# Last adapter's input side in another PSUM bank, its base products ahead of their place, and the third group's places behind the first expert tile

### What does this kernel compute?

```python
# x: 8 sequences x 256 tokens x 256 channels, float32
x = x + ffn0(cond0(x))                  # layer 0: adapter + layernorm, ternary FFN with a depthwise conv
def cond1(x):                           # layer 1's adapter: one weight set per sequence
    z = relu(x @ Wd + bd)               # 256 -> 128
    y = x + z @ Wu + bu                 # 128 -> 256: residual, product, bias
    return layernorm(y) * g + b
def ffn1(xf):                           # 16 experts, 4 per token, chosen in 2 of 4 groups
    combine = route(xf @ router.T)      # sigmoid, group ranks, top 4, weights
    return sum(combine[:, e:e+1] * ((silu(xf @ gate[e].T) * (xf @ up[e].T)) @ down[e].T)
               for e in range(16))
x = x + ffn1(cond1(x))
```

### What does the change do?

The last sequence's transposed input and its hidden product go to `p_pair[1]` in place of `p_a`, so that `p_a` holds only its output; its residual and bias products (`adapter1_base`) are issued one half before and one half after its hidden product, and its two up products (`adapter1_up`) one before and one after the logits of sequence 6. Two `keep_clock` matmuls stand ahead of its transposes. The third group's places go to `p_c` in place of `p_pair[1]` and stand behind the first expert tile's step in place of ahead of it, and the 14 and 6 `keep_clock` matmuls around them become 16 ahead of the first tile. `x_by_width(1)` waits for the adapter's relu and no longer for the third group's destinations. On VectorE `adapter1_stats` of the last sequence stands behind `group_ranks(2)`.

```diff
@@ -339,13 +339,16 @@
         def p_ad(b):
             return p_c if b == 1 else p_a
 
+        def p_ad1_in(b):
+            return p_pair[1] if b == NB - 1 else p_c
+
         def p_ad1(b):
             return p_a if b == NB - 1 else p_c
 
         def places_bank(h):
             if h < EARLY_GROUPS - 1:
                 return p_tok
-            return p_pair[1] if h == EARLY_GROUPS else p_a
+            return p_c if h == EARLY_GROUPS else p_a
 
         block = ctx.enter_context(nc.Block())
 
@@ -681,11 +684,10 @@
                 elif b < NB - 1:
                     pe.wait_ge(s_lg, b)
                 else:
-                    pe.wait_ge(s_deq, NB)
-                    pe.wait_ge(s_dest, EARLY_GROUPS)
+                    pe.wait_ge(s_silu, NP * NB)
                 for k in range(DK):
                     for j in range(TB):
-                        ins = pe.transpose(p_ad1(b)[:, k * S + j * P:k * S + (j + 1) * P],
+                        ins = pe.transpose(p_ad1_in(b)[:, k * S + j * P:k * S + (j + 1) * P],
                                            xs[:, TB * b + j, k * P:(k + 1) * P], ident[:])
                 ins.then_inc(s_x1T, 1)
 
@@ -693,28 +695,42 @@
                 pe.wait_ge(s_x1Te, b + 1)
                 pe.wait_ge(s_p1[b % 2], N_P1 * seq(b))
                 for k in range(DK):
-                    ins = pe.matmul(p_ad1(b)[:, 0:S], wdn[b % 2][:, k, :], x1T[:, k, :], start=k == 0, stop=k == DK - 1)
+                    ins = pe.matmul(p_ad1_in(b)[:, 0:S], wdn[b % 2][:, k, :], x1T[:, k, :], start=k == 0, stop=k == DK - 1)
                 ins.then_inc(s_zk, 1)
 
-            def adapter1_out(b):
-
-                pe.wait_ge(s_zr, b + 1)
+            def adapter1_base(b, j):
                 if b < PE_BIAS:
                     pe.wait_ge(s_x1b, b + 1)
+                    pe.matmul(p_ad1(b)[:, j * D:(j + 1) * D], ident[:], x1b[:, j, :], start=True, stop=False)
+                else:
+                    pe.wait_ge(s_p1[b % 2], N_P1 * seq(b))
+                    if b == NB - 1:
+                        pe.wait_ge(s_deq, NB)
+                        pe.wait_ge(s_dest, EARLY_GROUPS)
+                    pe.matmul(p_ad1(b)[:, j * D:(j + 1) * D], ident[:], xs[:, TB * b + j, :],
+                              start=j == 0 or b < NB - 1, stop=False, skip_group_check=b == NB - 1 and j == 1)
+                    pe.matmul(p_ad1(b)[:, j * D:(j + 1) * D], ones[0:1, :], bup[b % 2][0:1, :], start=False, stop=False,
+                              skip_group_check=b == NB - 1 and j == 1)
+
+            def adapter1_up(b, j):
+                pe.wait_ge(s_zr, b + 1)
+                ins = pe.matmul(p_ad1(b)[:, j * D:(j + 1) * D], zk[:, j * P:(j + 1) * P], wup[b % 2][:],
+                                start=False, stop=True, skip_group_check=b == NB - 1 and j == 1)
+                if j == TB - 1:
+                    ins.then_inc(s_yk, 1)
+
+            def adapter1_out(b):
+
+                pe.wait_ge(s_zr, b + 1)
                 for j in range(TB):
-                    if b < PE_BIAS:
-                        pe.matmul(p_ad1(b)[:, j * D:(j + 1) * D], ident[:], x1b[:, j, :], start=True, stop=False)
-                    else:
-                        pe.matmul(p_ad1(b)[:, j * D:(j + 1) * D], ident[:], xs[:, TB * b + j, :], start=True, stop=False)
-                        pe.matmul(p_ad1(b)[:, j * D:(j + 1) * D], ones[0:1, :], bup[b % 2][0:1, :], start=False, stop=False)
-                    ins = pe.matmul(p_ad1(b)[:, j * D:(j + 1) * D], zk[:, j * P:(j + 1) * P], wup[b % 2][:],
-                                    start=False, stop=True)
-                ins.then_inc(s_yk, 1)
+                    adapter1_base(b, j)
+                    adapter1_up(b, j)
 
             def normed_by_width(b):
                 pe.wait_ge(s_xf, b + 1)
                 if b == NB - 1:
                     pe.wait_ge(s_lg, b)
+                    pe.wait_ge(s_dest, EARLY_GROUPS + 1)
                 for k in range(DK):
                     for j in range(TB):
                         ins = pe.transpose(p_c[:, k * S + j * P:k * S + (j + 1) * P], xf[:, j, k * P:(k + 1) * P], ident[:])
@@ -740,7 +756,7 @@
                     pe.wait_ge(s_x1, TB * p_tok_use["sequence"] + 1)
                     p_tok_use["places"] = h + 1
                 elif h == EARLY_GROUPS:
-                    pe.wait_ge(s_silu, NP * NB)
+                    pe.wait_ge(s_lg, NB - 1)
                 else:
                     pe.wait_ge(s_deq, NB)
                     if h >= EARLY_GROUPS:
@@ -817,11 +833,15 @@
             ffn_out(NB - 1, 0)
             adapter1_out(NB - 2)
             ffn_out(NB - 1, 1)
+            keep_clock(p_tok[:, 512:1024], 2)
             adapter1_in(NB - 1)
+            adapter1_base(NB - 1, 0)
             adapter1_hidden(NB - 1)
+            adapter1_base(NB - 1, 1)
             normed_by_width(NB - 2)
+            adapter1_up(NB - 1, 0)
             logits(NB - 2)
-            adapter1_out(NB - 1)
+            adapter1_up(NB - 1, 1)
             tile_expert = {}
 
             def experts(first):
@@ -831,7 +851,7 @@
             def x_by_width(n):
                 wait_loaded(pe, n)
                 if n == 1:
-                    pe.wait_ge(s_dest, EARLY_GROUPS + 1)
+                    pe.wait_ge(s_zr, NB)
                 if n >= 2:
                     pe.wait_ge(e_xTc, n - 1)
                 for k in range(DK):
@@ -873,9 +893,7 @@
                 pe.wait_ge(s_ew, 2 * (NB - 4) * 16)
                 pe.wait_ge(s_table, 1)
                 experts(0)
-                keep_clock(p_pair[0][:, :], 14)
-                places(2)
-                keep_clock(p_pair[0][:, :], 6)
+                keep_clock(p_tok[:, 512:1024], 16)
                 pe.wait_ge(s_dest, EARLY_GROUPS)
                 pe.wait_ge(s_x1, TB * NB)
                 x_by_width(0)
@@ -909,6 +927,7 @@
 
             start_experts()
             steps(0, 1)
+            places(2)
             normed_by_width(NB - 1)
             steps(1, 3)
             logits(NB - 1)
@@ -1023,11 +1042,11 @@
 
             def adapter1_x(b):
                 act.wait_ge(s_x1T, b + 1)
-                copy(x1T[:].rearrange("p k t -> p (k t)"), p_ad1(b)[:, :]).then_inc(s_x1Te, 1)
+                copy(x1T[:].rearrange("p k t -> p (k t)"), p_ad1_in(b)[:, :]).then_inc(s_x1Te, 1)
 
             def adapter1_relu(b):
                 act.wait_ge(s_zk, b + 1)
-                act.activation(zk[:], p_ad1(b)[:, 0:S], ACT.Relu, bias=bdn[b % 2][:, 0:1]).then_inc(s_zr, 1)
+                act.activation(zk[:], p_ad1_in(b)[:, 0:S], ACT.Relu, bias=bdn[b % 2][:, 0:1]).then_inc(s_zr, 1)
 
             def normed_by_width(b):
                 act.wait_ge(s_xfT, b + 1)
@@ -1559,8 +1578,8 @@
             adapter1_norm(NB - 2)
             keep_logits(NB - 2)
             group_sums(2)
+            group_ranks(2)
             adapter1_stats(NB - 1)
-            group_ranks(2)
             top_experts(2)
             choices(2)
             weights(2)
```

More of the change, by code:

```diff
@@ L695, in adapter1_hidden @@
                 for k in range(DK):
-                    ins = pe.matmul(p_ad1(b)[:, 0:S], wdn[b % 2][:, k, :], x1T[:, k, :], start=k == 0, stop=k == DK - 1)
+                    ins = pe.matmul(p_ad1_in(b)[:, 0:S], wdn[b % 2][:, k, :], x1T[:, k, :], start=k == 0, stop=k == DK - 1)
                 ins.then_inc(s_zk, 1)
+            def adapter1_base(b, j):
+                if b < PE_BIAS:
+                    pe.wait_ge(s_x1b, b + 1)
+                    pe.matmul(p_ad1(b)[:, j * D:(j + 1) * D], ident[:], x1b[:, j, :], start=True, stop=False)
[8 more added lines that the diff above has]
+                              skip_group_check=b == NB - 1 and j == 1)
@@ L699, in adapter1_out @@
+            def adapter1_up(b, j):
[4 more added lines that the diff above has]
+                    ins.then_inc(s_yk, 1)
             def adapter1_out(b):
                 pe.wait_ge(s_zr, b + 1)
-                if b < PE_BIAS:
-                    pe.wait_ge(s_x1b, b + 1)
```

### What does the profiler show before the change?

How to read it: one execution, slowest core, us unless ns; L and a number is a source line. 1 busy time by engine, 2 the same in 40 slices (tenths; PEclk the granted TensorE clock), 3 DMA queues, 4 the chain that set the end, 5 groups by cost and what they waited for, 6 DMA issues and landing times.

```text
span 369.1 us, 7448 instructions
## 1 busy us (share of the span) xinstructions
PE 330.7 (90%) x1906; PEld 249.6 (68%) x1906; DVE 271.6 (74%) x887; ACT 206.5 (56%) x421; POOL 176.7 (48%) x220
## 2 busy tenths in 40 slices
PE   8977798999996939979887978999999999999994
PEld 3543676868685738866554466878888888888841
DVE  1489899999999999899952655783456556555596
ACT  1558778778789736994554057555544444443301
POOL 4510001212121038786774157777777777655630
PEclk9988999999999976999995698999999999999999
DMA  6635367757554006273272635898855554679696
GB/s 218 206 89 91 110 135 251 219 103 240 145 202 72 0 8 137 88 149 111 91 154 71 189 96 139 213 236 237 277 185 153 170 150 134 193 216 365 238 358 227
DMA packets 56119, 61.53 MB, mean 167 GB/s; under 512 B 10754, under 2 KB 51213, under 8 KB 56080
## 3 DMA queue, kind: packets, MB, share of 16 engines
q1 hardware_dynamic: 47440, 41.83, 43.4%
q0 software_dynamic: 6864, 16.86, 13.0%
q10 hardware_dynamic: 1776, 2.38, 1.9%
HBM read 39.85 MB, written 23.15 MB: 171 GB/s over the span
## 4 chain that ended last, share of the span: by engine, by line
PE 50%; DVE 32%; issue 7%; POOL 5%; ACT 4%; DVEq 0%; ACTq 0%; POOLq 0%
PE p_tok L847 18%; PE p_tok L869 9%; PE p_pair L838 5%; DVE cb L1255 4%; PE p_tok L571 3%; POOL sent L527 3%; DVE cb L1260 2%; DVE gb L1244 2%; DVE q L1269 2%; DVE ya L1208 2%; DVE ya L1204 2%; DVE yk L1204 2%; DVE bn_c L1196 1%; DVE bn_a L1196 1%; DVE q L1229 1%
## 5 line engine op out<-in xcount | busy, mean ns | idle before, releaser
L847 PE MATMUL p_tok<-gate_up,x1T 128*128 x316 | 82.2, 383 | 0.0
L527 POOL DMA_INDIRECT sent<-rows,dest x64 | 63.9, 998 | 29.0 <-issue 18.0
L1478 DVE SCALAR_TENSOR_TENSOR ya<-zk,act,p_tok 128x128 f32<-128x128 f32 x79 | 27.4, 347 | 52.9 <-ACT zk L1060 51.7
L847 PEld LDWEIGHTS p_tok<-gate_up,x1T 128*128 128x128 f32 x316 | 54.6, 193 | 4.2
L935 ACT ACTIVATE x1T<-p_pair 128x256 f32<-128x256 f32 x79 | 30.2, 383 | 39.4 <-PE p_pair L838 39.4
L869 PE MATMUL p_tok<-down,za 128*128 x158 | 48.4, 388 | 0.0
L1060 ACT ACTIVATE zk<-p_tok 128x128 f32<-128x128 f32 x79 | 22.0, 278 | 35.4 <-PE p_tok L847 35.4
L558 POOL DMA_INDIRECT done<-zb,home x31 | 30.9, 997 | 10.9 <-issue 5.5
L838 PE MATMUL p_pair<-ident,act 128*128 128x128 f32 x158 | 30.6, 276 | 1.5 <-DVE dest L1407 1.5
L869 PEld LDWEIGHTS p_tok<-down,za 128*128 128x128 f32 x158 | 24.1, 192 | 6.9 <-issue 1.0
L838 PEld LDWEIGHTS p_pair<-ident,act 128*128 128x128 f32 x158 | 22.3, 143 | 9.5 <-issue 1.9
(11 more groups left out here) (275 smaller groups left out, 739.8 us busy)
## 6 DMA issues: line engine op xcount, KB each, us to landing
act<-sent SPq DMA_DIRECT2D x79, 129.0 KB, 2.5
gate_up<-in_gate_upT SPq DMA_DIRECT2D x4, 1024.0 KB, 6.8
rows<-done SPq DMA_DIRECT2D x8, 512.0 KB, 7.1
sent<-pad SPq DMA_DIRECT2D x17, 129.0 KB, 5.2
ga<-in_l_gamma SPq DMA_DIRECT2D x16, 128.0 KB, 3.2
be<-in_l_beta SPq DMA_DIRECT2D x16, 128.0 KB, 4.5
down<-in_downT SPq DMA_DIRECT2D x4, 512.0 KB, 7.7
xTb<-in_xT SPq DMA_DIRECT2D x7, 256.0 KB, 3.0
```

The costliest lines, as they stand in the source:

```text
L527: pool.indirect_dma_start(out=sent[:, :], in_=rows[:, t % RT, c, :], in_offset=None, out_offset=bass.IndirectOffsetOnAxis(ap=dest[:, t, c: ...
L847: ins = pe.matmul(p_tok[:, n % 2 * 512:n % 2 * 512 + 2 * HI], xTe[n % 2][:, k, :], gate_up[:, bass.ds(e, 1), k, :], start=k == 0, stop=k = ...
L1478: dve.scalar_tensor_tensor(he[n % 2], sg[n % 2], xr[n % XR][:, D + 1:D + 2], p_tok[:, n % 2 * 512 + HI:n % 2 * 512 + 2 * HI], ALU.mult, AL ...
```

### What were the times without the change?

| | before |
|---|---|
| median of 3 runs | 369.75 us |
| the profiled execution, its own time | 370.94 us |
| its span | 369.1 us |
| PE busy | 330.7 us (90%) |
| DVE busy | 271.6 us (74%) |
| ACT busy | 206.5 us (56%) |
| POOL busy | 176.7 us (48%) |
| mean granted TensorE clock | 0.954 of full speed |

### Faster or slower?

The edit saved 0.67% of the run time.

The changed kernel takes 368.09 us (median of 20 runs, 367.33 to 370.28), where the kernel before took 371.55 us in its 20 runs beside it (369.03 to 373.58). The ratio is 0.9933, with a 95% interval of 0.9913 to 0.9953: faster by 0.7%, or 1.7 to 3.2 us; the two medians lie 3.5 us apart. The profiled executions have spans of 366.0 us and 369.1 us. A ratio leaves out runs more than 1.5% above the fastest run of the same kernel, which matters only for the last two experiments, where one run of 364.75 us leaves 6 of the 19 runs of the kernel before.

The account below looks back on a forecast made before the run. From about 216 us TensorE was taken as the bound, its start set by VectorE's normed rows. Terms 5.0 + 0.7 - 0.5 - 0.5 gave about 4.7 us; allowing partly for half clock, 365.3 us was predicted, range 363.8 to 367.8.

Parts of the forecast that it names:

- VectorE's 4.98 us of waiting for the last adapter's output go whole: VectorE's idle time ahead of the last adapter's statistics, 4.98 us, vanishes whole if the logits keep their time.
- the gain comes from two sides, one of them VectorE's new order (ranks ahead of statistics): Ahead of the last adapter's statistics, ranks going first and early residual and bias products together remove the 4.98 us idle.
- 0.7 us from an unbroken full clock, less 0.5 us for the early products: Transposes and logits come about 0.7 us earlier at full clock; base products may delay sequence 6's transposes about 0.5 us.
- 0.5 us lost as the places stand behind the first tile: Places wait some 2 us for the first tile's step, and TensorE stands until the normed rows: about 0.5 us back.
- everything behind hangs on the same rows and moves with them: All work behind the last sequence's normed rows moves earlier with them, by the sum of about 4.7 us.
- the sum: Gain on the path to the expert tiles: 5.0 + 0.7 - 0.5 - 0.5, about 4.7 us.
- a stretch at half clock behind TensorE's longer waits: Waits around the first tile bring half clock into expert tiles; with late places delaying the norm, all gain lost, about 371 us.

Follow-up runs that it names:

- the last two experiments: VectorE's old order put back in the changed kernel (367.93 us, ratio 1.0019); VectorE's new order made alone in the kernel before (368.46 us, ratio 1.0006).

### Why was the prediction wrong in size?

365.3 us was forecast, 368.09 us measured. Distances below are counted from VectorE's statistics of sequence 6, near 190 us, the last point ahead of the change.

**The main cause.** The change moved the last sequence's transposes, and with them the start of the expert run, forward by 5.96 us, and lost 2.66 us of that because TensorE's granted clock fell to 0.50 (1.2 GHz) for the expert tiles behind them. With matmuls of ones in the two waits around the first tile the clock stayed at 1.00, the stretch from the transposes to the fifth tile took 4.31 us as in the kernel before in place of 6.97 us, and the kernel took 364.0 us in place of 368.09 us. That is 4.1 us less; in the profiled executions 2.66 us of the difference lie in this stretch and 0.9 us in a second stretch at half clock farther on.

**The base.** The forecast, 4.45 us off the 369.75 us of three runs, started from a median that lay 1.8 us below that of the 20 runs beside the changed kernel (371.55 us). Counted from those, the same gain would have ended at 367.1 us, so a part of the miss in the time itself is the draw of the base. The gain fell short all the same: 3.5 us between the medians, 1.7 to 3.2 us by the interval of the ratio.

**Forecast: VectorE's 4.98 us of waiting for the last adapter's output go whole.** Right. In the changed kernel the statistics start without a wait. It was the early products that did it: with the residual, bias and first up products put back behind the logits VectorE waited 3.81 us again, and the kernel took 371.67 us, no faster than the one before (ratio 1.0006, interval 0.9979 to 1.0034).

**Forecast: the gain comes from two sides, one of them VectorE's new order (ranks ahead of statistics).** Wrong for the changed kernel. With the old order put back in it, the transposes kept their distance (19.85 us, against 19.87 us in the changed kernel). The new order alone in the kernel before won 1.15 us of distance. One idle stretch cannot be won twice.

**Forecast: 0.7 us from an unbroken full clock, less 0.5 us for the early products.** Direction right, size too small. VectorE's copy of the logits stands at a distance of 7.67 us (198.19 less 190.52) where it was 8.89 us (199.09 less 190.20): 1.22 us in place of 0.2 us. The early products held the transposes of sequence 6 back by 0.06 us only (5.23 us against 5.17 us behind the same point), since they ended only 0.2 us after the normed rows were ready.

**Forecast: 0.5 us lost as the places stand behind the first tile.** Too much: VectorE's addition of the places starts 0.10 us behind the end of its instruction ahead, at 207.25 us, and from the copy of the logits to the transposes the change won 4.74 us, 0.24 us less than the whole wait of 4.98 us. With the adapter's products late again the same move cost 1.40 us.

**Forecast: everything behind hangs on the same rows and moves with them.** This is the step that failed. Up to the transposes the sum gave 4.7 us and 5.96 us were measured; from there to the fifth tile 2.66 us were lost, so what stands behind the transposes did not move with them. The prediction had named this way, a stretch at half clock behind TensorE's longer waits, but gave it no term of its own: it priced it, together with a late norm, at the whole gain, and allowed only 0.25 us between the sum and the forecast. Its price could be estimated: four transposes took 1.12 and 0.66 us at the two levels, and in the kernel before TensorE worked through the 4.31 us behind the transposes almost without a break, so at half clock they become up to 7.3 us; 6.97 us were measured. That it might come could be read as well: the prediction itself called TensorE's waits longer (they measured 2.11 and 3.18 us), and in the kernel before the clock had fallen near 196 us after waits of 0.69 and 1.22 us in a row. It was no certainty, since the wait of 1.50 us ahead of its second tile (214.38 us) was followed by full clock. Of TensorE's clock the Trainium skill says, in "TensorE: Matmul & The Clock Gate", section "Part 1: The HAM clock gate", that a hardware monitor lowers and restores it by how busy the engine has recently been. The runs here agree: with only the wait behind the first tile filled the clock was at 1.00 for the tiles and the kernel took 364.65 us, with only the one ahead of it filled the clock was at 0.52 and the kernel took 368.12 us.

**What is left of the difference.** From the fifth tile to the end before and after take the same, 144.5 and 144.4 us. Both have a second stretch at half clock a few microseconds on (0.66 and 0.71 in their windows of 226 to 231 and 221 to 226 us); the four executions whose windows there show 1.00 throughout take 142.9 to 143.5 us for this part. Such stretches are a part of the scatter of each kernel's own times, but not all of it: two kept executions came about 2 us late to the statistics of sequence 6, ahead of all that was changed, and why was not tested.

**The smaller change.** With VectorE's new order alone the kernel before took 368.46 us, as fast as the whole change within 0.4 us. Of the 3.1 us by which that lies below the median beside it (371.6 us), only 1.15 us are shown to be the order's. The large change earns its place once the clock is kept: with the waits filled it took 364.0 us.

### What carries over to other kernels?

When work is moved out of a late stretch into earlier waits, look at the waits that remain on the bounding engine, and put the first microseconds behind them into the sum at half clock, as a term with a chance. A gain on the path is whole only if TensorE comes out of its wait at full clock: cheap matmuls into a free PSUM bank, few enough to end when the awaited data comes, kept 2.66 us here. When two parts of a change fill the same idle stretch, count it once, and measure the smaller part alone. And where three runs of a kernel differ by 2.5 us, take the base from more of them before a forecast hangs on it.

### What was not expected of the hardware?

- With eight matmuls of ones (3.01 us) in the second wait, behind 3.0 us of work on the first tile and the places, the clock came back from half to full by about 209 us, ahead of the tiles; in the changed kernel, where that wait was empty, it stayed at 0.50 through 4 us of unbroken work from 212 to 216 us.
- The same wait does not lower the clock in every execution: the 1.75 us that TensorE waits around the scores of the last sequence were followed by half clock in the kernel before (0.66 in 226 to 231 us), and by full clock in the kernel before with the ranks first (1.00 in every window from 212 us on). Of the eight kept executions four show the fall there and four do not.
